# Half of a shared unit's down product behind the expert tiles, ScalarE's order at the first tiles, and the router weights among the tiles

## The chip, the cores and the metric

The kernel runs on one core of a Trainium2 chip. The metric is device time in microseconds for one execution of the whole program; lower is better. A core has TensorE (matrix products and transposes into the accumulation banks `ps`), VectorE, ScalarE, GpSimd and SyncE (SP). They run side by side and wait for one another by semaphores. DMAs are issued from SP's, ScalarE's and GpSimd's queues.

## The reference

A small vision tower in float32 on 576 tokens (16 images of 36 patches, width 256). After patch embedding, two attention layers and two dense feed-forward layers comes a mixture of experts, and only this last layer is touched by the change:

```python
logits = x_flat @ gate_w.T
scores = jax.nn.softmax(logits, axis=-1)
_, topk_ids = jax.lax.top_k(scores, 2)
w = scores * one_hot(topk_ids, 8).sum(axis=1)
gu = jnp.einsum('nh,eih->nei', x_flat, experts_gate_up)     # 8 experts, 2 * 352 wide
g, u = (gu[..., :352], gu[..., 352:])
h = jax.nn.silu(g) * u
expert_out = jnp.einsum('nei,ehi->neh', h, experts_down)
out = jnp.einsum('neh,ne->nh', expert_out, w)
shared = silu(x_flat @ shared_gate_w.T) * (x_flat @ shared_up_w.T) @ shared_down_w.T   # 704 wide
shared_weight = jax.nn.sigmoid(x_flat @ shared_expert_gate_w.T)
out = out + shared_weight * shared
h = h + out
```

## The kernel before

Products that must be close to float32 are made of three matmuls (`exact`, lines 1706 to 1708): each operand is split into an upper part (fp32r) and the remainder, and upper x upper, lower x upper and upper x lower are summed in one bank. So every weight and every activation of this layer is split first: ScalarE copies the upper part (`wslot`, `hhi`, `xT_hi`, `hT_hi`), and VectorE or GpSimd subtracts to get the lower one.

Ten blocks of weights are loaded in the order of `LOADS`: loads 0 and 1 are the two units of 352 into which the shared expert is cut, loads 2 to 9 the eight experts. Each load is two DMAs, 704 KB of gate/up weights and 384 KB of down weights (`load_weights`), into one of eight slots. SP issues loads 0 to 6, ScalarE loads 7, 8 and 9, since these go to slots that are in use until then. ScalarE's `split_weights(j, part)` waits until both DMAs of load j have landed, whichever part it splits. GpSimd makes the lower parts of loads 0 to 5, VectorE those of 6 to 9.

The layer runs in three stages.

1. Shared gate/up: twelve steps (two units, two halves of 288 tokens, three chunks of the 352 features). In each, TensorE makes gate and up, ScalarE the silu, VectorE the product `hraw` (L1608). Between the steps TensorE and VectorE do the routing: top two experts, the place of each token in its expert's rows, and the table that tells which tile belongs to which expert. GpSimd scatters each token's row to its places in `xd` in DRAM. Then comes the down product of the first shared unit: six groups of 96 tokens, nine matmuls each (`shared_down(0, g)`), which VectorE adds into `acc`, weighted by the shared expert's sigmoid `swt`. `swt` and the weights `wts` of the two chosen experts come from `route_weights` (L1518 to L1530), which VectorE runs just ahead of the product of the last shared step.
2. Sixteen expert tiles of 128 rows. In step t TensorE turns the rows of tile t+1 (L2287), makes tile t's gate/up (`tile_up`, 12 matmuls of 352 columns), turns tile t-1's hidden values (L2318) and makes tile t-2's down product. ScalarE and VectorE give `xT_hi` and `xT_lo`, the silu and the product `hp`, `hT_hi` and `hT_lo`; ScalarE copies the result to `yrow`, and GpSimd scatters it to `yd` in DRAM (L710). SP loads the row blocks `xrow` four tiles ahead into `ROW_SLOTS` = 12 slots. Turned rows go through one bank, 5, so the transposes of the next tile wait for `xT_lo` of the one ahead.
3. The down product of the second shared unit (six groups), added to `acc`; then SP loads the two expert rows of each token (`chosen`, three DMAs, issued once all of `yd` has landed), VectorE mixes them into `acc` with `wts` (L1671, four instructions for each of three chunks of 192 tokens), and SP stores three chunks.

Each engine runs its own list of instructions strictly in the order in which its block in the code issues them; no scheduler moves anything. The order is written by hand, in the loops shown here.

Of the kernel before, what the change touches and what calls it, by code (L numbers as in the profile page):

```python
# [40 lines left out]
TOK = IMGS * SEQ  # L41
# [33 lines left out]
SHARED_DOWNS = GROUPS  # L75
SHARED_BANK = ((5, 6, 7, 0, 1, 2), (0, 1, 2, 3, 5, 0))
# [8 lines left out]
ROW_SLOTS = 12  # L85
# [9 lines left out]
BLOCKS = len(LOADS)  # L95
RAW_SEMS = 5
# [3 lines left out]
DVE_LOW = ((6, 0), (6, 1), (7, 0), (8, 0), (7, 1), (9, 0), (8, 1), (9, 1))  # L100
# [71 lines left out]
def tower(nc, patches, w_proj, w_kqv, cols, consts, consts2, wp1, wp2, w1x, b1x, w2x, b2x, wo,  # L172
          qkv_w, kv_b, out_w, ffn_w1, ffn_w2, route_w, moe_gu, moe_down, out):
    with ExitStack() as ctx:
# [128 lines left out]
        with ExitStack() as reg:  # L303
# [15 lines left out]
        wraw = [at(f"wraw{s}", [128, WSLOT], 77888 + 4 * WSLOT * s) for s in range(EXP)]  # L319
        dn1_hi = at("dn1_hi", [128, DOWN], 56192, F32R)  # L320
# [5 lines left out]
        hid = [(at("hhi0", [128, MC, TOK], 21120, F32R), at("hlo0", [128, MC, TOK], 28032, F32R)),  # L326
               (at("hhi1", [128, MC, TOK], 37472, F32R), at("hlo1", [128, MC, TOK], 44384, F32R))]
        hraw = [at("hraw0", [128, MC, TOK], 28032), at("hraw1", [128, MC, TOK], 44384)]
# [3 lines left out]
        row_at = [223584 + 1056 * i for i in range(3)] + [74496 + 1056 * i for i in range(3)] + [64384]  # L332
        row_at += [65536 + 1056 * i for i in range(5)]
# [11 lines left out]
        hT_lo = at("hT_lo", [128, 2, MC, TILE], 24192, F32R)  # L345
        xT_hi = at("xT_hi", [128, 2, CH, TILE], 16512, F32R)
        xT_lo = at("xT_lo", [128, 2, CH, TILE], 18560, F32R)
        hp = at("hp", [128, 2, MOE_I], 31360)
        sil_t = at("sil_t", [128, 2, MOE_I], 34176)

        small_at = [71744]
# [31 lines left out]
        assert small_at[0] <= 74496  # L383
# [88 lines left out]
        def weight_part(j, part):  # L472

            s = LOADS[j][2]
# [3 lines left out]
            return wslot[:, s, lo:lo + n], wslot[:, s, hi:hi + n], wraw[s][:, lo:lo + n]  # L478

# [13 lines left out]
        def shared_out(e, g):  # L493
            return ps[0:RT, SHARED_BANK[e][g], 0:EMB]

# [218 lines left out]
        def _(act):  # L714
# [279 lines left out]
            def high_part(n):  # L994

                e, t, m = moe_step(n)
                r = MCH[m][1]
                act.wait_ge(S["h_mul"], n + 1)
                act.activation(hid[e][0][0:r, m, half(t)], hraw[e][0:r, m, half(t)], ACT.Copy).then_inc(S["h_hi"], 1)
# [23 lines left out]
            for n in range(UPS):  # L1023
# [59 lines left out]

            x_high(0)
            for t in range(TILES + 2):
                if t + 1 < TILES:
# [10 lines left out]
                if t < 2 * (BLOCKS - 7):  # L1097
                    split_weights(7 + t // 2, t % 2)

        @block.vector  # L1100
        def _(dve):
# [335 lines left out]
            def split_weights(j, part):  # L1437

                lo, hi, raw = weight_part(j, part)
                dve.wait_ge(S["w_hi"], 2 * j + part + 1)  # L1440
# [73 lines left out]
            def route_weights():  # L1514

                dve.wait_ge(S["r_exp"], HALVES)
                less = sel.rearrange("p t k c e -> p (t k c e)")[:, 0:HALVES * RC * (ROUTE + 1)]                    .rearrange("p (t c e) -> p t c e", t=HALVES, c=RC)
                dve.tensor_scalar(less[:, :, :, :], rex[:, :, :, :], -1.0, 1.0, ALU.mult, ALU.add)  # L1518
                link(dve.tensor_scalar(rtok[:, :, :, :], rex[:, :, :, :], 1.0, None, ALU.add))
                dve.tensor_scalar(swt[:, :].rearrange("p (t c) -> p t c", t=HALVES), less[:, :, :, EXP], 0.5, None, ALU.mult)  # L1520
# [56 lines left out]
            def shared_low(e, t):  # L1577
# [3 lines left out]
                for part, r in ((whole, 128), (tail, MCH[-1][1])):  # L1581
                    last = dve.tensor_tensor(hid[e][1][0:r, part, half(t)], hraw[e][0:r, part, half(t)],
                                             hid[e][0][0:r, part, half(t)].bitcast(F32), ALU.subtract)
# [14 lines left out]
            for n in range(UPS):  # L1598
# [9 lines left out]
                dve.tensor_tensor(hraw[e][0:r, m, half(t)], sil[0:r, n % 2, :], ps[0:r, up_slot(n)[1], 0:HT], ALU.mult)\  # L1608
# [3 lines left out]
                if n == UPS - 2:  # L1612
                    route_weights()

            def add_shared(e, g):

                dve.wait_ge(S["down_mm"] if e == 0 else S["last_mm"], g + 1)
                dve.scalar_tensor_tensor(out=acc[:, g, :], in0=shared_out(e, g), scalar=swt[:, g:g + 1],
                                         in1=acc[:, g, :], op0=ALU.mult, op1=ALU.add).then_inc(S["acc_done"], 1)

            dve.wait_ge(S["acc_copied"], HALVES)
            for g in range(GROUPS - 1):
                add_shared(0, g)
# [9 lines left out]
            def tile_product(t):  # L1633
# [4 lines left out]
                dve.tensor_tensor(hp[:, t % 2, :], sil_t[:, t % 2, :], ps[:, 1 + 2 * (t % 2), 0:MOE_I], ALU.mult)\  # L1638
# [11 lines left out]
            add_shared(0, GROUPS - 1)  # L1650
            for t in range(TILES + 1):
# [805 lines left out]
```

## Time and profile before

| | us |
|---|---|
| three runs | 308.94, 309.25, 309.27 (median 309.25) |
| profiled execution | 309.22 |
| its span, first to last instruction | 307.4 |
| TensorE busy | 285.2 (93%) |
| VectorE busy | 194.0 (63%) |
| ScalarE busy | 163.4 (53%) |
| GpSimd busy | 124.7 (41%) |

Busy time is the time in which an engine had at least one compute instruction running. Matmuls overlap, so their rows' durations add up to more than the time that passes; the distance from one start to the next is what one of them costs in a stream. The granted clock of TensorE is given as a share of 2.4 GHz; 0.50 is its lower level, 1.2 GHz. "Idle before" is what an engine waited just ahead of a row, with the instruction that released it. A DMA's row on a queue is its issue alone; its landing is given as the time from issue to the last byte.

### The profile page before, as it was taken

Reading aid. Unit: us, or ns where it says so; the run is one execution under the profiler, and the core shown is the slowest. Engines: PE = TensorE matmul, PEld = TensorE weight load, DVE = VectorE, ACT = ScalarE, POOL = GpSimd, SP = SyncE. Lnnn points to the kernel's source line nnn. Section 1 sums busy time; section 2 is a strip of 40 time slices with the busy share of each in tenths; the row PEclk is TensorE's granted clock in tenths of the full one; section 3 lists DMA queues with packets and bytes.
Section 4 is the critical chain, followed back from the end, with each engine's and each line's share of the span. In section 5 each row is a group of like instructions: output and inputs, shape, how many; then the busy total and the mean of one; then the engine's idle time right before and its main releaser. Section 6 shows DMA issues by size and latency. Waiting matters only on the chain.

```text
span 307.4 us, 6594 instructions
## 1 busy us (share of the span) xinstructions
PE 285.2 (93%) x2345; PEld 231.5 (75%) x2345; DVE 194.0 (63%) x432; ACT 163.4 (53%) x320; POOL 124.7 (41%) x128
## 2 busy tenths in 40 slices
PE   8898999999898999999999999899979999999990
PEld 5878876675443455766758988899979999999880
DVE  0754875553667414689978796687594877643336
ACT  3545747763672462657334766376835775444400
POOL 7186377430797002000000099957894133233220
PEclk9999999999999999999999999999997999999996
DMA  7999400006999951900003000192229522211144
GB/s 245 425 418 429 173 1 5 2 2 210 357 205 193 217 91 27 402 10 2 2 4 142 2 0 2 24 405 86 80 69 322 189 97 72 71 51 38 51 140 127
DMA packets 24031, 41.39 MB, mean 135 GB/s; under 512 B 8032, under 2 KB 17864, under 8 KB 23488
## 3 DMA queue, kind: packets, MB, share of 16 engines
q1 hardware_dynamic: 15328, 34.11, 34.1%
q10 hardware_dynamic: 7024, 3.37, 5.5%
q0 software_dynamic: 1648, 3.50, 3.5%
q8 instruction: 20, 0.33, 0.4%
q14 instruction: 11, 0.09, 0.1%
HBM read 30.78 MB, written 10.19 MB: 133 GB/s over the span
## 4 chain that ended last, share of the span: by engine, by line
PE 70%; DVE 13%; ACT 7%; issue 4%; DMA 2%; SPq 2%; DVEq 1%; ACTq 0%
PE ps L1706 11%; PE ps L1708 10%; PE ps L1707 10%; PE ps L1686 4%; PE ps L1692 3%; PE ps L1700 3%; PE ps L1918 3%; PE ps L1949 3%; PE ps L1791 3%; PE ps L1805 3%; PE ps L1769 2%; PE ps L1682 2%; DMA X<-patches 2%; PE ps L2318 2%; DVE acc L1671 2%
## 5 line engine op out<-in xcount | busy, mean ns | idle before, releaser
L668 POOL TENSOR_TENSOR wslot<-wraw,wslot 128x352 fp32r<-128x352 f32 (+1 forms) x34 | 34.3, 1008 | 2.5
L710 POOL DMA_INDIRECT yd<-yrow,xrow x16 | 17.8, 1111 | 42.1 <-ACT yrow L1082 42.1
L684 POOL CAST rows<-cst 96x6 uint32<-96x6 f32 x2 | 0.3, 192 | 54.0 <-DVE xlo L1135 54.0
L938 ACT ACTIVATE wslot<-wraw 128x1408 fp32r<-128x1408 f32 (+1 forms) x19 | 21.2, 1121 | 1.9 <-issue 1.9
L1706 PE MATMUL ps<-wslot,xT_hi 128*128 x64 | 21.9, 343 | 0.0
L1708 PE MATMUL ps<-wslot,xT_hi 128*128 x64 | 20.6, 323 | 0.0
L1707 PE MATMUL ps<-wslot,xT_lo 128*128 x64 | 20.6, 323 | 0.0
L1918 PE MATMUL ps<-w1a,xn 128*64 x32 | 15.6, 605 | 0.6 <-issue 0.6
L1638 DVE TENSOR_TENSOR hp<-sil_t,ps 128x352 f32<-128x352 f32 x16 | 8.3, 520 | 12.3 <-PE ps L1708 8.6
L1918 PE MATMUL ps<-w1s,xn 128*64 128x512 f32 x32 | 15.6, 605 | 0.0
L1949 PE MATMUL ps<-w2a,hgT 128*64 x64 | 15.5, 385 | 0.0
L1949 PE MATMUL ps<-w2s,hgT 128*64 128x256 f32 x64 | 15.5, 385 | 0.0
L1706 PE MATMUL ps<-xhi,wslot 128*128 128x288 f32 (+1 forms) x48 | 15.3, 319 | 0.0
L1706 PE MATMUL ps<-wslot,hT_hi 128*128 (+1 forms) x48 | 14.8, 309 | 0.2 <-DVE hT_lo L1646 0.2
L697 POOL DMA_INDIRECT xd<-rows,place x12 | 11.5, 960 | 6.8 <-issue 5.9
L1708 PE MATMUL ps<-xlo,wslot 128*128 128x288 f32 (+1 forms) x48 | 14.1, 294 | 0.0
L1707 PE MATMUL ps<-xhi,wslot 128*128 128x288 f32 (+1 forms) x48 | 14.1, 294 | 0.0
L1074 ACT ACTIVATE hT_hi<-ps 128x384 fp32r<-128x384 f32 x16 | 7.9, 492 | 11.0 <-PE ps L2318 11.0
L1682 PE MATMUL ps<-pad 128*128 128x256 f32 x44 | 12.7, 436 | 1.1 <-POOL pad L569 1.1
L724 ACT ACTIVATE sq<-xc 128x576 f32<-128x576 f32 x10 | 6.8, 683 | 12.8 <-DVE xc L1113 12.6
L1708 PE MATMUL ps<-wslot,hT_hi 128*128 (+1 forms) x48 | 13.4, 280 | 0.0
L1707 PE MATMUL ps<-wslot,hT_lo 128*128 (+1 forms) x48 | 13.4, 280 | 0.0
(296 smaller groups left out, 943.4 us busy)
## 6 DMA issues: line engine op xcount, KB each, us to landing
xd<-pad SPq DMA_DIRECT2D x1, 6144.0 KB, 39.2
wraw<-moe_gu SPq DMA_DIRECT2D x7, 704.0 KB, 5.9
w1a<-w1x SPq DMA_DIRECT2D x1, 4096.0 KB, 16.0
w2a<-w2x SPq DMA_DIRECT2D x1, 4096.0 KB, 24.9
wraw<-moe_down SPq DMA_DIRECT2D x6, 384.0 KB, 5.7
wraw<-moe_gu ACTq DMA_DIRECT2D x3, 704.0 KB, 5.0
xrow<-xd SPq DMA_DIRECT2D x16, 128.5 KB, 2.1
fw<-ffn_w SPq DMA_DIRECT2D x2, 1024.0 KB, 10.4
```

What stands on the lines that cost most here:

```text
L668: pool.tensor_tensor(lo[:, piece], raw[:, piece], hi[:, piece].bitcast(F32), ALU.subtract)\
L697: pool.indirect_dma_start(xd, bass.IndirectOffsetOnAxis(place[:, t, k, c:c + 1], 0), tok_rows[t][:, k, c, :], None).then_inc(x_out[t], 16)
L710: pool.indirect_dma_start(yd, bass.IndirectOffsetOnAxis(xrow[t % ROW_SLOTS][:, EMB:EMB + 1].bitcast(U32), 0), yrow[:, t % 2, :], None).the ...
L938: act.activation(hi, raw, ACT.Copy).then_inc(S["w_hi"], 1)
L1682: pe.matmul(ps[:, bank, 0:EMB], pad[:, 0:128], pad[:, :], start=True, stop=True)
L1686: last = pe.matmul(ps[:, bank, 0:HT], w[:, k, 128 * m:128 * m + 128], x[:, k, half(t)], start=(k == 0), stop=(k == ks - 1))
L1692: last = pe.matmul(ps[:, NORM_BANK[k][t], 0:HT], ones_mean, src[:, c, half(t)], start=(c == 0), stop=(c == CH - 1))
L1706: pe.matmul(bank, whi, xh, start=first, stop=False)
L1707: pe.matmul(bank, wlo, xh, start=False, stop=False)
L1708: return pe.matmul(bank, whi, xl, start=False, stop=final)
L1918: pe.matmul(ps[64 * i:64 * i + 64, p % 2, :], xn[:, k, slot(2 * p + i)], up_weights(p, i, k), start=(k == 0), stop=False)
L1949: last = pe.matmul(ps[64 * i:64 * i + 64, 4, 0:EMB], hgT[:, p % 2, k, 64 * i:64 * i + 64], down_weights(p, i, k), start=False, stop=(k == ...
```

## The change

Six edits that belong together:

- Of the first shared unit's down product only groups 0 to 2 (the first half of the tokens) stay ahead of the tiles (`shared_early`, banks 6, 7, 4). Groups 3 to 5 are made behind the tiles, in one sum with the second unit's (`shared_late`: groups 0 to 2 nine matmuls, groups 3 to 5 eighteen).
- The slot of the first unit's weights is given to load 9 by then, so its down weights are loaded a second time, in ScalarE's tile step 2, to a place of their own (`dn0_raw`), copied by ScalarE in step 6 and split by VectorE in step 8. Room for this comes from the row slots, 7 instead of 12, and from other places for `hp`, `sil_t` and `hT_lo`.
- ScalarE serves the rows of tile 0 before it issues load 7, and those of tile 1 before load 8 and before the down part of load 6 is split. The gate/up part of load 6 is split before the last `hhi`. Load 9 is issued behind load 7's first split instead of ahead of it.
- VectorE's `route_weights` is cut in two: `swt` stays where it was, the expert weights are made in its tile step 10.
- VectorE serves tile 0's `xT_lo` before it adds any group to `acc`.
- At the end VectorE mixes chunk 0 after the adds of groups 0 to 3, chunk 1 after group 4's, chunk 2 after group 5's, where it had made all adds first.

On ScalarE, at the turn from the shared units to the tiles. `wraw_53`, `_56`, `_57`, `_55` are the raw weights of loads 6, 7, 8 and 9; `raw_in2` is the semaphore of load 7's DMAs. Before:

```order
L999 ACTIVATE hhi_66<-hraw_69 96x288 [waits h_mul]
L483 DMA wraw_56<-moe_gu 128x1408 [waits x_out0,gu_mm]
L484 DMA wraw_56<-moe_down 128x768
L483 DMA wraw_57<-moe_gu 128x1408
L484 DMA wraw_57<-moe_down 128x768
L938 ACTIVATE wslot<-wraw_53 128x1408 [waits raw_in1]
L938 ACTIVATE wslot<-wraw_53 128x768 [waits raw_in1]
L1060 ACTIVATE xT_hi<-ps 128x256 [waits x_t] x2
L1067 ACTIVATE sil_t<-ps 128x352 [waits gu_mm]
L483 DMA wraw_55<-moe_gu 128x1408 [waits down_mm]
L484 DMA wraw_55<-moe_down 128x768
L938 ACTIVATE wslot<-wraw_56 128x1408 [waits raw_in2]
```

After:

```order
L1064 ACTIVATE xT_hi<-ps 128x256 [waits x_t]
L494 DMA wraw_56<-moe_gu 128x1408 [waits x_out0,gu_mm]
L495 DMA wraw_56<-moe_down 128x768
L1064 ACTIVATE xT_hi<-ps 128x256 [waits x_t]
L494 DMA wraw_57<-moe_gu 128x1408
L495 DMA wraw_57<-moe_down 128x768
L949 ACTIVATE wslot<-wraw_53 128x768 [waits raw_in1]
L1071 ACTIVATE sil_t<-ps 128x352 [waits gu_mm]
L949 ACTIVATE wslot<-wraw_56 128x1408 [waits raw_in2]
L494 DMA wraw_55<-moe_gu 128x1408 [waits down_mm]
L495 DMA wraw_55<-moe_down 128x768
L1064 ACTIVATE xT_hi<-ps 128x256 [waits gu_mm,x_t]
```

Both `xT_hi` now stand apart, each ahead of a load; the split of load 7's gate/up part (128x1408 from `wraw_56`) follows the first silu as before, and load 9 is behind it. The third `xT_hi` is behind this split in both.

On VectorE, at the end of the shared units. `sel`, `rex`, `rsum`, `wts` belong to the router weights, `hraw` is the product of the last shared step, `xT_lo` belongs to the tiles. Before:

```order
L1522 RECIPROCAL sel<-sel 96x6 [waits dve_step]
L1523 TENSOR_TENSOR rex<-rtok,sel 96x6x8 [waits dve_step]
L1524 TENSOR_TENSOR rex<-rtok,sel 96x6 [waits dve_step]
L1525 TENSOR_REDUCE rsum<-rex 96x6 [waits dve_step]
L1527 RECIPROCAL wts<-rsum 96x3 [waits dve_step]
L1527 RECIPROCAL wts<-rsum 96x3
L1530 TENSOR_TENSOR wts<-rex,wts 96x3 [waits dve_step]
L1530 TENSOR_TENSOR wts<-rex,wts 96x3
L1608 TENSOR_TENSOR hraw_69<-sil,ps 96x288 [waits gu_mm,silu,dve_step]
L1618 SCALAR_TENSOR_TENSOR acc<-ps,swt,acc 96x256 [waits down_mm,acc_copied]
L1618 SCALAR_TENSOR_TENSOR acc<-ps,swt,acc 96x256 [waits down_mm] x4
L1630 TENSOR_TENSOR xT_lo<-ps,xT_hi 128x256 [waits xt_hi]
```

After:

```order
L1540 TENSOR_SCALAR sel<-rex 96x60 [waits r_exp]
L1541 TENSOR_SCALAR swt<-sel 96x6 [waits dve_step]
L1633 TENSOR_TENSOR hraw_72<-sil,ps 96x288 [waits gu_mm,silu,dve_step]
L1669 TENSOR_TENSOR xT_lo<-ps,xT_hi 128x256 [waits xt_hi]
L1643 SCALAR_TENSOR_TENSOR acc<-ps,swt,acc 96x256 [waits down_mm,acc_copied]
L1643 SCALAR_TENSOR_TENSOR acc<-ps,swt,acc 96x256 [waits down_mm] x2
L1669 TENSOR_TENSOR xT_lo<-ps,xT_hi 128x256 [waits xt_hi]
L1677 TENSOR_TENSOR hp_95<-sil_t,ps 128x352 [waits gu_mm,silu]
L1461 TENSOR_TENSOR wslot<-wraw_53,wslot 128x1408 [waits w_hi]
```

Only two of the router's rows are left ahead of `hraw`; the three adds to `acc` come behind the first `xT_lo`, where five of six came ahead of it.

The diff, cut to its core (places in memory and the new axis of `hid` and `hraw` left out):

```diff
+EARLY_BANK = (6, 7, 4)
+LATE_BANK = (0, 1, 2, 3, 5, 4)
-ROW_SLOTS = 12
+ROW_SLOTS = 7
-DVE_LOW = ((6, 0), (6, 1), (7, 0), (8, 0), (7, 1), (9, 0), (8, 1), (9, 1))
+DVE_LOW = ((6, 0), (6, 1), (7, 0), (8, 0), (7, 1), (9, 0), (8, 1), (9, 1), (LATE, 1))
...
@@ ScalarE
+            split_weights(6, 0)
             high_part(UPS - 1)
-            act.wait_ge(S["gu_mm"], gate_up(n, 1))
-            act.wait_ge(x_out[0], 16 * TOP * RC)
-            load_weights(act, 7)
-            load_weights(act, 8)
-            split_weights(6, 0)
-            split_weights(6, 1)
...
             x_high(0)
+            act.wait_ge(S["gu_mm"], gate_up(UPS - 1, 1))
+            act.wait_ge(x_out[0], 16 * TOP * RC)
+            load_weights(act, 7)
+            x_high(1)
+            load_weights(act, 8)
+            split_weights(6, 1)
             for t in range(TILES + 2):
-                if t + 1 < TILES:
+                if 1 <= t < TILES - 1:
                     x_high(t + 1)
                 if t < TILES:
                     tile_silu(t)
-                if t == 0:
-                    act.wait_ge(S["down_mm"], GROUPS)
-                    load_weights(act, 9)
...
                 if t < 2 * (BLOCKS - 7):
                     split_weights(7 + t // 2, t % 2)
+                if t == 0:
+                    act.wait_ge(S["down_mm"], SHARED_DOWNS)
+                    load_weights(act, 9)
+                if t == 2:
+                    act.wait_ge(x_out[1], 16 * TOP * RC)
+                    act.dma_start(dn0_raw[:, :], moe_down[0]).then_inc(raw_in[LATE % RAW_SEMS], 16)
+                if t == 2 * (BLOCKS - 7):
+                    split_late()
@@ VectorE
                 if n == UPS - 2:
-                    route_weights()
+                    shared_weights()
...
+            def mix(c):
+                dve.wait_ge(S["acc_done"], RC + 2 * c + 2)
+                dve.wait_ge(y_in[c], 16)
...
             x_low(0)
-            add_shared(0, GROUPS - 1)
+            dve.wait_ge(S["acc_copied"], HALVES)
+            for g in range(RC):
+                add_shared(g)
...
-                if t == 8:
+                if t == 9:
                     shared_low(1, 1)
-            dve.wait_ge(S["acc_done"], GROUPS)
-            for g in range(GROUPS):
-                add_shared(1, g)
-            dve.wait_ge(S["acc_done"], 2 * GROUPS)
-            for c in range(RC):
-                dve.wait_ge(y_in[c], 16)
...
+                if t == 10:
+                    route_weights()
+            dve.wait_ge(S["acc_done"], RC)
+            for g in range(4):
+                add_late(g)
+            mix(0)
+            add_late(4)
+            mix(1)
+            add_late(5)
+            mix(2)
@@ TensorE
+            def shared_late(g):
...
+                t, rows = g // RC, group(g % RC)
+                units = (1,) if t == 0 else (0, 1)
+                for e in units:
+                    lower, upper, _ = weight_part(1 if e else LATE, 1)
+                    for m, (_, r) in enumerate(MCH):
+                        o = EMB * m
+                        last = exact(shared_out(LATE_BANK[g]), hid[e][0][0:r, t, m, rows], hid[e][1][0:r, t, m, rows],
+                                     upper[0:r, o:o + EMB], lower[0:r, o:o + EMB],
+                                     e == units[0] and m == 0, e == units[-1] and m == MC - 1)
+                last.then_inc(S["last_mm"], 1)
...
-            for g in range(GROUPS - 1):
-                shared_down(0, g)
+            shared_early(0)
+            shared_early(1)
             turn_rows_in(0)
-            shared_down(0, GROUPS - 1)
+            shared_early(2)
...
             for g in range(GROUPS):
-                shared_down(1, g)
+                shared_late(g)
```

## Rows read from the trace of the kernel before

**Rows 1.** the page, its part on the chain that ended last, by engine

```profile
PE 70%; DVE 13%; ACT 7%; issue 4%; DMA 2%; SPq 2%; DVEq 1%; ACTq 0%
```

**Rows 2.** stretches: us, TensorE busy (count), granted clock, DMA share, GB/s

```profile
224.00:238.00 14.00, 12.24 (x85) 0.88 0.63 213
230.00:231.00 1.00, 1.00 (x9) 0.93 0.30 39
233.00:234.00 1.00, 1.00 (x7) 0.50 1.00 406
```

**Rows 3.** timeline of TensorE: start, us, operation [idle before <-releaser]

```profile
224.80 0.28 PE L1706 MATMUL ps<-wslot,hhi 128*96 128x256 f32 x1
...
225.86 0.29 PE L1706 MATMUL ps<-wslot,hhi 128*96 128x256 f32 x1
...
229.91 0.36 PE L1706 MATMUL ps<-wslot,hhi 128*96 128x256 f32 x1 [1.76 <-DVE hraw L1608]
```

**Rows 4.** timeline of VectorE, around the router weights

```profile
224.56 0.57 DVE L1518 TENSOR_SCALAR sel<-rex 96x60 f32<-96x60 f32 x1
...
225.27 0.86 DVE L1520 TENSOR_SCALAR swt<-sel 96x6 f32<-96x6 f32 x1
...
229.40 0.45 DVE L1608 TENSOR_TENSOR hraw<-sil,ps 96x288 f32<-96x288 f32 x1
```

**Rows 5.** timeline of TensorE, tiles and first late group

```profile
239.89 0.41 PE L2287 MATMUL ps<-cst,xrow 128*128 128x128 f32 x2 [0.16 <-DVE xT_lo L1630]
...
242.13 0.49 PE L2318 MATMUL ps<-cst,hp 128*128 128x128 f32 x3
...
243.53 0.38 PE L2287 MATMUL ps<-cst,xrow 128*128 128x128 f32 x2
...
278.86 0.38 PE L2287 MATMUL ps<-cst,xrow 128*128 128x128 f32 x2
...
292.58 0.28 PE L1706 MATMUL ps<-dn_hi,hhi 128*96 128x256 f32 x1
```

**Rows 6.** timeline of ScalarE and its DMA queue, load 7 and its split

```profile
229.95 0.34 ACTq L483 DMA_DIRECT2D wraw<-moe_gu  x1
...
237.19 1.38 ACT L938 ACTIVATE wslot<-wraw 128x1408 fp32r<-128x1408 f32 x1 [0.41 <-issue]
238.48 0.37 ACT L1060 ACTIVATE xT_hi<-ps 128x256 fp32r<-128x256 f32 x1
```

**Rows 7.** tile `wraw`: load 7's two DMAs, then load 8's second

```profile
DMA to landing us min/median/max: 4.0/4.0/4.0
...
DMA to landing us min/median/max: 4.6/4.6/4.6
...
DMA to landing us min/median/max: 6.4/6.4/6.4
```

**Rows 8.** tile `xrow`: first row load, then those of 234 to 238 us

```profile
DMA to landing us min/median/max: 2.1/2.1/2.1
...
DMA to landing us min/median/max: 3.6/4.8/6.0
```

**Rows 9.** timeline of VectorE, tile step and mixing

```profile
275.00 0.56 DVE L1646 TENSOR_TENSOR hT_lo<-ps,hT_hi 128x384 fp32r<-128x384 f32 x1 [0.27 <-ACT hT_hi L1074]
276.21 0.42 DVE L1630 TENSOR_TENSOR xT_lo<-ps,xT_hi 128x256 fp32r<-128x256 f32 x1 [0.66 <-ACT xT_hi L1060]
...
299.65 5.20 DVE L1671 SCALAR_TENSOR_TENSOR acc<-chosen,wts,acc 96x256 f32<-96x256 f32 x12
```

**Rows 10.** timeline of SP's DMA queue, the `chosen` loads

```profile
295.92 1.32 SPq L558 DMA_DIRECT2D chosen<-yd  x3
```

**Rows 11.** tile `chosen`, the first of its three loads

```profile
DMA to landing us min/median/max: 3.6/3.6/3.6
```

**Rows 12.** timeline of GpSimd, tile 0's output scatter

```profile
244.90 1.25 POOL L710 DMA_INDIRECT yd<-yrow,xrow  x1 [10.40 <-ACT yrow L1082]
```

**Rows 13.** line 710, the scatters of 240 to 250 us

```profile
DMA to landing us min/median/max: 2.7/2.9/3.2
```

More of the change, by code:

```diff
@@ L95 @@
 BLOCKS = len(LOADS)
+LATE = BLOCKS
 RAW_SEMS = 5
@@ L331, in tower @@
         acc = at("acc", [RT, GROUPS, EMB], 217440)
-        row_at = [223584 + 1056 * i for i in range(3)] + [74496 + 1056 * i for i in range(3)] + [64384]
-        row_at += [65536 + 1056 * i for i in range(5)]
+        row_at = [223584 + 1056 * i for i in range(3)] + [74688 + 1056 * i for i in range(3)] + [36352]
         assert len(row_at) == ROW_SLOTS
@@ L472, in weight_part @@
         def weight_part(j, part):
+            if j == LATE:
+                return dn0_lo[:, :], dn0_hi[:, :], dn0_raw[:, :]
             s = LOADS[j][2]
@@ L998, in high_part @@
                 act.wait_ge(S["h_mul"], n + 1)
-                act.activation(hid[e][0][0:r, m, half(t)], hraw[e][0:r, m, half(t)], ACT.Copy).then_inc(S["h_hi"], 1)
+                act.activation(hid[e][0][0:r, t, m, :], hraw[e][0:r, t, m, :], ACT.Copy).then_inc(S["h_hi"], 1)
             def route_exp(t):
@@ L1581, in shared_low @@
                 for part, r in ((whole, 128), (tail, MCH[-1][1])):
-                    last = dve.tensor_tensor(hid[e][1][0:r, part, half(t)], hraw[e][0:r, part, half(t)],
-                                             hid[e][0][0:r, part, half(t)].bitcast(F32), ALU.subtract)
+                    last = dve.tensor_tensor(hid[e][1][0:r, t, part, :], hraw[e][0:r, t, part, :],
+                                             hid[e][0][0:r, t, part, :].bitcast(F32), ALU.subtract)
                 last.then_inc(S["h_lo"], 1)
@@ L1607, in _ @@
                     dve.wait_ge(S["x_turned"], 2)
-                dve.tensor_tensor(hraw[e][0:r, m, half(t)], sil[0:r, n % 2, :], ps[0:r, up_slot(n)[1], 0:HT], ALU.mult)\
+                dve.tensor_tensor(hraw[e][0:r, t, m, :], sil[0:r, n % 2, :], ps[0:r, up_slot(n)[1], 0:HT], ALU.mult)\
                    .then_inc(S["h_mul"], 1)
@@ L1612, in _, with add_shared, add_late @@
                 if n == UPS - 2:
-                    route_weights()
-            def add_shared(e, g):
-                dve.wait_ge(S["down_mm"] if e == 0 else S["last_mm"], g + 1)
-                dve.scalar_tensor_tensor(out=acc[:, g, :], in0=shared_out(e, g), scalar=swt[:, g:g + 1],
+                    shared_weights()
+            def add_shared(g):
+                dve.wait_ge(S["down_mm"], g + 1)
+                dve.scalar_tensor_tensor(out=acc[:, g, :], in0=shared_out(EARLY_BANK[g]), scalar=swt[:, g:g + 1],
                                          in1=acc[:, g, :], op0=ALU.mult, op1=ALU.add).then_inc(S["acc_done"], 1)
-            dve.wait_ge(S["acc_copied"], HALVES)
-            for g in range(GROUPS - 1):
-                add_shared(0, g)
+            def add_late(g):
+                dve.wait_ge(S["last_mm"], g + 1)
+                dve.scalar_tensor_tensor(out=acc[:, g, :], in0=shared_out(LATE_BANK[g]), scalar=swt[:, g:g + 1],
+                                         in1=acc[:, g, :], op0=ALU.mult, op1=ALU.add).then_inc(S["acc_done"], 1)
+            def mix(c):
+                dve.wait_ge(S["acc_done"], RC + 2 * c + 2)
+                dve.wait_ge(y_in[c], 16)
+                for k in range(TOP):
+                    for g in (2 * c, 2 * c + 1):
+                        last = dve.scalar_tensor_tensor(out=acc[:, g, :], in0=chosen[:, g, k, :], scalar=wts[:, k, g:g + 1],
+                                                        in1=acc[:, g, :], op0=ALU.mult, op1=ALU.add)
+                    if k < TOP - 1:
+                        link(last)
+                last.then_inc(S["mixed"], 1)
             def x_low(t):
@@ L1659, in _ @@
                     split_weights(*DVE_LOW[t])
-                if t == 8:
+                if t == 9:
                     shared_low(1, 1)
-            dve.wait_ge(S["acc_done"], GROUPS)
-            for g in range(GROUPS):
-                add_shared(1, g)
-            dve.wait_ge(S["acc_done"], 2 * GROUPS)
-            for c in range(RC):
-                dve.wait_ge(y_in[c], 16)
-                for k in range(TOP):
-                    for g in (2 * c, 2 * c + 1):
-                        last = dve.scalar_tensor_tensor(out=acc[:, g, :], in0=chosen[:, g, k, :], scalar=wts[:, k, g:g + 1],
-                                                        in1=acc[:, g, :], op0=ALU.mult, op1=ALU.add)
-                    if k < TOP - 1:
-                        link(last)
-                last.then_inc(S["mixed"], 1)
+                if t == 10:
[8 more added lines that the diff above has]
+            mix(2)
         @block.tensor
@@ L2219, in shared_down @@
                     pe.wait_ge(norm_act[1], NORM_ACT["root", 5])
-                if e == 0 and g == RC:
-                    pe.wait_ge(S["h_mul"], UPS)
-                if e == 1 and g == GROUPS - 1:
-                    pe.wait_ge(S["acc_done"], GROUPS + 1)
-                lower, upper, _ = weight_part(e, 1)
+                if g == 2:
+                    pe.wait_ge(S["routed"], DONE["table", 1])
+                lower, upper, _ = weight_part(0, 1)
                 for m, (_, r) in enumerate(MCH):
```

82 lines of the change are left out of this document (51 added, 31 removed).

## The prediction

> **What bounds the kernel now.** I read first the chain that ended last [rows 1]: 70% of it is TensorE's, so what lengthens or shortens TensorE's own row of work moves the end. Next the table of stretches [rows 2]: 224 to 238 us, where the shared units end and the expert tiles begin, got a mean clock of 0.88. Everything that the change touches starts at 224.80 us, where the first shared down product follows the last gate/up product back to back. TensorE's rows from there [rows 3] show a group of nine matmuls in 1.06 us (224.80 to 225.86) and, after three such groups, a wait of 1.76 us for VectorE's product `hraw`, until 229.91. About 1 us after TensorE resumes its clock goes from 2.4 to 1.2 GHz: 0.93 granted in 230 to 231 us, 0.50 in 233 to 234. A mean of 0.88 over 14 us is 1.7 us of full speed lost, or 3.4 us at the lower level. The tiles then repeat every 3.53 us (ten of them from 243.53 to 278.86), and the first late shared group starts at 292.58 us [rows 5].
>
> The sum is made against the profiled execution, 309.22 us for a span of 307.4 us, so 1.8 us lie outside the span. The median of the runs shown is 309.25 us, the same within 0.03.
>
> **Router weights.** Before, ten kinds of VectorE steps from 224.56 us, most of them each waiting for the one ahead, hold `hraw` of the last shared step back until 229.40 us [rows 4]. After, only the two of L1518 and L1520 stand there, 0.57 and 0.86 us, so `hraw` starts near 226.0. No shared down product waits for it any more; the first to need it is the first tile's gate/up at about 228.5. So TensorE's 1.76 us wait goes, and what preceded the fall of the clock with it. The other steps come in VectorE's tile step 10. Such a step (here from `hT_lo` at 275.00 on) is free at 275.56 and takes up the next `xT_lo` at 276.21 [rows 9]; TensorE wants that by 278.86, so with its own 0.42 us and 0.14 of handover there are 2.7 us of room. The steps cost at most 3.5 us (229.40 less L1520's end at 226.13, and 0.2 for L1519), which is 0.8 too much. How they run without GpSimd's weight splits beside them, which were on there and are over in step 10, no row shows; below, they fit the room and cost nothing. I take 0.
>
> **Head of the tiles, TensorE.** Three of the six groups of the first shared unit stay: 224.80 + 2 x 1.06 = 226.92 for the first rows' transposes (0.14), then the third group to 228.12. The first rows, asked for at 224.5, took 2.1 us [rows 8] and are in, hidden. `xT_hi` on ScalarE and `xT_lo` on VectorE take 0.42 us each, done at 228.16, just behind the third group. Tile 0's gate/up runs 2.0 us from about 228.5 (239.89 to 242.13 is one with its transposes [rows 5]) to 230.54, tile 1's from 230.7 to 232.7, the turn of tile 0's hidden rows to 232.94. With no other wait TensorE would begin tile step 2, the transposes of tile 3's rows, at 233.1; before it did at 239.89. That is 6.8 us earlier: 3 x 1.06 = 3.2 of moved groups, 1.76 of wait, 1.6 of clock and 0.2 of small gaps.
>
> **Head of the tiles, ScalarE: a wait put in.** Step 2 needs `xT_lo` of tile 2, that needs `xT_hi` of tile 2, and this stands on ScalarE behind the split of load 7's gate/up half, which waits for both DMAs of load 7. Before, load 7 was issued at 229.95 and 0.37 later, its DMAs took 4.0 and 4.6 us, so it was in after 4.97, at 234.92, and the split began at 237.19, 2.3 us after the data [rows 6, 7]. Now load 7 is issued behind tile 0's `xT_hi`, near 227.4, the split is in line for it after tile 0's silu, near 230.9, and ScalarE stands until the data are in. Load 8's second DMA took 6.4 us [rows 7], 6.8 with the 0.37, as an upper bound for load 7. Its own 4.97 was without a row load beside it; now those of tiles 3 to 5 are, 128.5 KB each, 0.3 us at the 406 GB/s of 233 to 234 us [rows 2], and row loads did stretch from 2.1 to 6.0 us beside weight loads [rows 8]. I take 4.97 + 2 x 0.3 = 5.6, near load 7's own rows: in at 233.0. The split holds the next `xT_hi` back 1.29 us (237.19 to 238.48 [rows 6]), and with 0.42 + 0.42 + 0.14 TensorE begins step 2 at 235.25 instead of 233.1: a wait of 2.1 us. Queued behind the split are also load 9 (issued while the split runs, free), tile 1's silu and tile 0's `hT_hi`, all done before TensorE's products of step 2 are. Kept at this point: 239.89 - 235.25 = 4.64 us.
>
> The Trainium skill (DMA: Bandwidth & Descriptors, "Issuing engines are not separate DMA queues") says that DMAs of every issuing engine run on the same 16 DMA engines and interleave. The stretched row load above agrees. It speaks against this order of ScalarE's work: by the rule the row loads cost load 7 the 0.6 us taken here, and if SP's loads were free of ScalarE's the sum would be 0.6 us lower.
>
> **Through the tiles.** The same instructions in the same order. New beside them: the reload of the first unit's down weights (384 KB, in step 2), a ScalarE copy and a VectorE split of 128x768 in steps 6 and 8. Steps with splits of 128x1408, 1.38 us on ScalarE [rows 6], kept the 3.53 us of the rest, so 0; 0.3 if the cover failed. Moving load 6's first split ahead of the last `hhi` fills ScalarE where it was idle: 0, and if it were late, it is 1.3 us before an `xT_hi` that needs ScalarE at 227.3 only. Seven row slots for twelve: 0, priced as a rival.
>
> **The end.** TensorE has nine group lengths after 292.58 instead of six, 9.5 us instead of 6.4. But the end was not TensorE's alone. The first `chosen` load, issued at 295.92, took 3.6 us, so it was in at 299.5, 6.9 us after 292.58, and the mixing, 12 instructions in 5.20 us, began at 299.65 [rows 9 to 11]. Nothing in that chain moves against the last tile. VectorE now mixes chunk 0 from that moment, adds group 4, mixes chunk 1, adds group 5, mixes chunk 2: 6.97 + 5.20 + two adds at 0.43 = 13.0 us after the first late group, against 12.27 before (304.85). By TensorE alone it would be 9.54 + 0.3 + 0.43 + 1.73 = 12.0. The later binds: +0.75 us, and -0.3 where the `chosen` load came early enough.
>
> **Sum.** -4.64 + 0.75 = -3.9 us: 309.22 - 3.9 = 305.3 us.
>
> **Rivals.** (A) *The new wait costs the clock again.* For: the one long wait of TensorE amid its work, 1.76 us, was followed by 1.2 GHz, and 2.1 is longer. Against: the fall came about 1 us after that wait was over, so it is no part of the wait itself and need not follow this one. 3.4 us at half speed: +1.7, 307.0. (B) *Load 7 is in sooner, or isn't waited for.* With 4.97 us 304.7; with no wait 309.22 - 6.8 + 0.75 = 303.2. (C) *Given back.* Load 7 in after 6.8 (+1.2), the clock falls (+1.7): 308.2; with 0.8 for the router's steps 309.0, no change. (D) *Slower, by the seven row slots.* The row load of tile t now waits until tile t-7's output has landed. From the end of its down product (243.53 for tile 0 [rows 5]) to its scatter at 244.90 [rows 12] and 2.7 to 3.2 us of landing [rows 13] are 4.1 to 4.6 us; 0.5 of issue and the row load's 2.1 to 6.0 make 6.7 to 11.1, and there is room for three tiles, 10.6. Above 10.6 the period of nine tiles (7 to 15) becomes a third of that chain, and from 12.1 us on it costs 9 x 0.5 = 4.5 us: 309.8 and more. For it: the 6.0 us. Against: that load ran beside weight loads that are all in by then.
>
> **Chances.** The forecast 305.3 (own range 304.7 to 306.2) 0.46; A 0.24; B 0.16; C 0.08; D and other losses of its size 0.06. A change below 0.2%, 0.6 us, cannot be told from none here. Faster: 0.46 + 0.24 + 0.16 + half of C = 0.90; same: the other half of C and 0.01 of D, 0.05; slower 0.05. The range 303.3 to 307.9 leaves out C, D and the bottom of B.
>
> **What would show it.** TensorE goes from the last shared gate/up into the tiles with no wait for `hraw`; its longest wait in the stretch is for `xT_lo`, before the transposes of tile 3's rows, 1.5 to 3.3 us, with ScalarE's split of 128x1408 ahead of it and an idle ScalarE ahead of that. The period stays 3.53 us, and from the first late group to the last mix are 13 us. It is wrong if TensorE runs through that place without a wait, if the period changes, or if the last mixes wait for TensorE and not for the `chosen` load.

## The result, and the profile after

| | before | changed |
|---|---|---|
| median of 14 runs each, us | 309.4 | 307.0 |
| lowest and highest, us | 308.32, 310.73 | 305.27, 308.40 |
| profiled execution, us (span) | 309.22 (307.4) | 308.40 (306.6) |

The ratio is 0.9911, 95% interval 0.9893 to 0.9929, or 2.75 us of 309.4; the two medians are 2.4 us apart. The forecast was 305.3 us, -3.9; the direction and the range (303.3 to 307.9) held, the point was 1.7 us too low. The execution that was profiled is the slowest of the 14, so the first question is what it has that a usual one has not.

TensorE's waits from 222 us on (waited for: us in all, times, longest). The wait for `hraw` [rows 3] is gone, and the one for `xT_lo` is there:

```profile
PE ps L2343 <- DVE xT_lo L1669: 3.3, 1, 3.3
PE ps L2376 <- DVE hT_lo L1685: 0.2, 1, 0.2
PE ps L1744 <- DVE hT_lo L1685: 0.2, 1, 0.2
```

ScalarE and its DMA queue, which answer to [rows 6] (start, us, operation, idle before):

```profile
227.36 0.39 ACT L1064 ACTIVATE xT_hi<-ps 128x256 fp32r<-128x256 f32 x1 [0.26 <-PE ps L2343]
227.42 0.34 ACTq L494 DMA_DIRECT2D wraw<-moe_gu  x1
...
230.87 0.45 ACT L1071 ACTIVATE sil_t<-ps 128x352 f32<-128x352 f32 x1
234.28 1.38 ACT L949 ACTIVATE wslot<-wraw 128x1408 fp32r<-128x1408 f32 x1 [2.96 <-DMA wraw<-moe_down]
...
235.56 0.37 ACT L1064 ACTIVATE xT_hi<-ps 128x256 fp32r<-128x256 f32 x1
```

Load 7 is issued at 227.42, as taken, and is in at 234.28, 6.86 us later; ScalarE stands for 2.96 us. Behind it, TensorE (it answers to [rows 3, 5]):

```profile
224.81 0.28 PE L1744 MATMUL ps<-wslot,hhi 128*96 128x256 f32 x1
...
228.35 0.41 PE L2343 MATMUL ps<-cst,xrow 128*128 128x128 f32 x2
...
232.73 0.49 PE L2376 MATMUL ps<-cst,hp 128*128 128x128 f32 x3
236.53 0.44 PE L2343 MATMUL ps<-cst,xrow 128*128 128x128 f32 x2 [3.31 <-DVE xT_lo L1669]
...
241.74 0.38 PE L2343 MATMUL ps<-cst,xrow 128*128 128x128 f32 x2
```

Up to 232.73 it runs as worked out (the turn of tile 0's hidden rows was to end at 232.94). Then it waits 3.31 us, and step 2 takes 5.2 us (236.53 to 241.74) where a tile takes 3.53. The stretches say why (us, then busy time of TensorE, its weight loads, VectorE, ScalarE, GpSimd; granted clock, DMA share, GB/s):

```profile
236.00:237.00 1.00, 0.47 (x3) 0.44 (x4) 1.00 (x3) 1.00 (x3) 0.00 (x0) 0.89 1.11 371
237.00:238.00 1.00, 1.00 (x4) 1.00 (x5) 1.00 (x2) 0.67 (x2) 0.00 (x0) 0.50 0.94 274
239.00:240.00 1.00, 1.00 (x5) 1.00 (x5) 0.00 (x0) 0.39 (x1) 0.00 (x0) 0.50 0.52 208
```

TensorE is granted 1.2 GHz soon after it resumes, as in [rows 2]. So this execution shows the two losses of rival C together, the late load and the clock; C's price was 308.2 us, and it took 308.40.

VectorE: the router's steps in tile step 10, against [rows 4]:

```profile
270.16 0.18 DVE L1545 TENSOR_SCALAR rtok<-rex 96x60 f32<-96x60 f32 x1
...
271.33 0.17 DVE L1549 TENSOR_TENSOR rex<-rtok,sel 96x6 f32<-96x6 f32 x1
...
272.29 0.43 DVE L1669 TENSOR_TENSOR xT_lo<-ps,xT_hi 128x256 fp32r<-128x256 f32 x1
```

They take 2.1 us and TensorE has no wait there. The step on 96x6 that stands at L1549 now took 1.01 us in its old place beside GpSimd's weight splits, and 0.17 here, where GpSimd makes none. Its row in the kernel before:

```profile
227.29 1.01 DVE L1524 TENSOR_TENSOR rex<-rtok,sel 96x6 f32<-96x6 f32 x1
```

The Trainium skill (SBUF — State Buffer, "Who interferes with whom") says that a VectorE instruction with two inputs in SBUF contends with a GpSimd instruction that reads SBUF; this pair of durations agrees.

The end, TensorE's first late group at 290.78, then VectorE, against [rows 9 to 11]:

```profile
290.78 0.28 PE L1744 MATMUL ps<-dn_hi,hhi 128*96 128x256 f32 x1
```

```profile
294.18 0.48 DVE L1649 SCALAR_TENSOR_TENSOR acc<-ps,swt,acc 96x256 f32<-96x256 f32 x1 [0.58 <-PE ps L1746]
296.30 0.48 DVE L1649 SCALAR_TENSOR_TENSOR acc<-ps,swt,acc 96x256 f32<-96x256 f32 x1 [1.65 <-PE ps L1746]
297.90 1.79 DVE L1658 SCALAR_TENSOR_TENSOR acc<-chosen,wts,acc 96x256 f32<-96x256 f32 x4 [1.12 <-DMA chosen<-yd]
299.62 0.47 DVE L1649 SCALAR_TENSOR_TENSOR acc<-ps,swt,acc 96x256 f32<-96x256 f32 x1
...
302.22 1.79 DVE L1658 SCALAR_TENSOR_TENSOR acc<-chosen,wts,acc 96x256 f32<-96x256 f32 x4
```

The mixing starts on the `chosen` load, 7.12 us after the first late group, and ends 13.23 us after it; 13.0 were forecast.

### The profile page after: what moved, and what is told of

It reads as the page before. It is cut to its first block, busy times and chain, and to the rows that moved or that the text cites. A ratio compares the mean times of both kernels' runs of the same rounds, so it can differ in the third digit from the quotient of the medians.

```text
span 306.6 us, 6602 instructions
## 1 busy us (share of the span) xinstructions
PE 284.7 (93%) x2345; PEld 231.9 (76%) x2345; DVE 193.3 (63%) x430; ACT 163.9 (53%) x321; POOL 126.0 (41%) x128
## 4 chain that ended last, share of the span: by engine, by line
PE 67%; DVE 11%; ACT 8%; DMA 6%; issue 5%; SPq 2%; DVEq 1%; ACTq 1%; POOL 0%; POOLq 0%
PE ps L1744 10%; PE ps L1745 9%; PE ps L1746 9%; PE ps L1724 4%; PE ps L1730 3%; PE ps L1738 3%; PE ps L1956 3%; PE ps L1987 3%; PE ps L1829 3%; PE ps L1843 3%; PE ps L1807 2%; PE ps L1720 2%; DMA wraw<-moe_down 2%; DMA X<-patches 2%; PE ps L2376 2%
## 5 line engine op out<-in xcount | busy, mean ns | idle before, releaser
L679 POOL TENSOR_TENSOR wslot<-wraw,wslot 128x352 fp32r<-128x352 f32 (+1 forms) x34 | 35.5, 1045 | 2.5
L1744 PE MATMUL ps<-wslot,xT_hi 128*128 x64 | 22.7, 355 | 0.0
L1745 PE MATMUL ps<-wslot,xT_lo 128*128 x64 | 21.3, 333 | 0.0
L1746 PE MATMUL ps<-wslot,xT_hi 128*128 x64 | 21.2, 332 | 0.0
```

The lines of the kernel that those rows point to most:

```text
L679: pool.tensor_tensor(lo[:, piece], raw[:, piece], hi[:, piece].bitcast(F32), ALU.subtract)\
L1744: pe.matmul(bank, whi, xh, start=first, stop=False)
L1745: pe.matmul(bank, wlo, xh, start=False, stop=False)
L1746: return pe.matmul(bank, whi, xl, start=False, stop=final)
```

## The experiments

Theory 1: the new loss is ScalarE's wait for load 7 inside tile step 0, and it costs what TensorE waits, plus 1.7 us where the clock falls behind it. Rivals: load 8, issued 1.4 us behind load 7, is what stretches it; the tiles or the tail lose the time. Each kernel was timed in five rounds beside the kernel before, but for the last. They ran on three chips, where the kernel before took 310.57 (experiments 1 to 4), 309.46 (5, 6, 8 and 9) and 309.55 us (7 and 10 to 12), so ratios are compared.

**1. router_alone.** The kernel before with the router's steps alone moved:

```diff
-                    route_weights()
+                    shared_weights()
...
+                if t == 10:
+                    route_weights()
```

> The kernel before with one edit: swt stays ahead of the last shared product, the other router steps go to VectorE's tile step 10. Theory 1 (the 1.76 us wait of TensorE for hraw and the low clock behind it are the router weights' doing, and load 7, issued before tile 0's rows are served, is in before its split is in line): both go, nothing takes their place, 309.2 - 1.76 - 1.6 = 305.9 us, which is below the whole change's 307.0. Theory 2 (the fall of the clock has another cause and stays): 307.5. Theory 3 (the wait for load 7 comes here too, since everything moves 3.3 us towards it): load 7 issued at 226.9, its split in line at 233.9, in only if it takes less than 7.0 us: 306 to 307, with a wait of TensorE for xT_lo in the trace.

Measured: 305.88 us, ratio 0.984 (0.9806 to 0.9874). The wait of 1.76 us is gone and the clock stays full from 224 to 244 us. Load 7 is issued at 226.00 and its split begins at 233.98; ScalarE does not wait for the data:

```profile
226.00 0.34 ACTq L483 DMA_DIRECT2D wraw<-moe_gu  x1
...
233.98 1.38 ACT L938 ACTIVATE wslot<-wraw 128x1408 fp32r<-128x1408 f32 x1 [0.43 <-issue]
```

The time is the 305.9 us of theory 1. But the kernel before took 310.57 us on this chip, so the gain is 4.7 us, where theory 1's two terms make 3.4; what gives the rest is open. One edit of the six gives 1.6%, no less than all together (0.9911), though on another chip. So the other five bring nothing net, or bring and lose.

**2. split7_step1.** The changed kernel with load 7's first split one tile step later, beside its second, and load 9 behind both:

```diff
-                if t < 2 * (BLOCKS - 7):
+                if t == 1:
+                    split_weights(7, 0)
+                if 1 <= t < 2 * (BLOCKS - 7):
...
-                if t == 0:
+                if t == 1:
```

> The changed kernel with load 7's first split moved from ScalarE's tile step 0 to step 1 (both parts there), load 9 issued behind it. Theory 1 (TensorE's 3.3 us wait is ScalarE standing for load 7's data): the wait for xT_lo goes; what is late next are the rows of tile 3, in at 233.9 in the changed kernel's trace against 233.1 wanted: a wait of about 0.8 us for the row load, clock full, 308.4 - 2.5 - 1.7 = 304.2 us against the changed kernel's profiled 308.4, and 303.5 to 304.5 in the median. Theory 2 (the row loads are the real bound at this place and come as late as load 7): the wait stays over 2.5 us, only its releaser is the row load, 306 to 307.

Measured: 303.87 us, ratio 0.9787 (0.975 to 0.9824), better than the kernel before and, across chips, than the changed one; load8_behind (experiment 3), which is close to the changed kernel, had 0.9909 on this chip. All that is left of the wait is 0.3 us, for a row load:

```profile
233.69 0.44 PE L2345 MATMUL ps<-cst,xrow 128*128 128x128 f32 x2 [0.31 <-DMA xrow<-xd]
```

The clock stays full and the first late group starts at 286.32 us, 2.97 us ahead of router_alone's 289.29. The tail is 0.43 us longer, which leaves 2.5: the difference of the two profiled executions (306.08 and 303.58); the medians on that chip are 2.0 apart. So the five other edits do pay together, and the wait had hidden it. The 2.97 us are close to the 3.2 of the three groups that moved behind the tiles; that half of the down product alone would pay is not shown, since the mixing between the late adds came with it (experiment 9). Rivals that put the loss in the tiles or the tail fall.

**3. load8_behind.** Load 8 goes behind load 7's first split:

```diff
-            load_weights(act, 8)
...
                 if t == 0:
+                    load_weights(act, 8)
                     load_weights(act, 9)
```

> The changed kernel with load 8 issued behind load 7's first split instead of ahead of it. Theory 1a (load 7 takes 6.9 us instead of 4.97 because load 8 runs beside it): both of its DMAs land within 5.2 us, TensorE's wait is 1.5 to 1.8 us, 306 us. Theory 1b (it is the row loads beside it): 6.5 us or more, the wait stays above 3 us, 307. In either case load 8 lands about 7 us after its issue, near 241, when its split is in line at 242.

Measured: 308.02 us, ratio 0.9909 (0.9878 to 0.994), no better than the change. Load 8 is not issued until load 7 is in, and still load 7 takes 6.40 us, near theory 1b's 6.5:

```profile
227.58 0.34 ACTq L494 DMA_DIRECT2D wraw<-moe_gu  x1
227.95 0.46 ACTq L495 DMA_DIRECT2D wraw<-moe_down  x1
233.98 1.38 ACT L949 ACTIVATE wslot<-wraw 128x1408 fp32r<-128x1408 f32 x1 [3.52 <-DMA wraw<-moe_down]
```

TensorE waits 3.49 us, and its clock is 0.58 in 236 to 240 us. So load 8 is not needed for a late load 7. That it is the row loads, as theory 1b has it, is not shown: no run took them away.

**4. split7_step1_load8.** Experiment 2, with load 8 also behind tile 0's silu (`if t == 0: load_weights(act, 8)`).

> Load 7's splits in step 1 and load 8 issued behind tile 0's silu (about 2.2 us later than in the changed kernel). If load 8 is what holds the rows of tile 3 back (landing 6.0 us after issue), they land within 3 us of issue at 227.9, near 231, and TensorE runs through with no wait over 0.5 us: 303.2 + 0 to 0.5, the best of the four. If the rows are held back by load 7 itself, as in the kernel with the splits in step 1 alone: 304.

Measured: 304.11 us, ratio 0.9778 (0.9734 to 0.9821), the same as experiment 2 within the intervals. No wait is over 0.2 us, but the first mix came 8.0 us after the first late group (6.7 in split7_step1), with the `chosen` load landing late. The rows of tile 3 took 5.0 us to land, against 5.4 in split7_step1, and not the 3 that were expected without load 8: it isn't what holds them back.

**5. whole_again.** The changed kernel unchanged, on the second chip.

> The changed kernel once more, as the measure for the other three on this chip and as a second look at load 7. Theory 1: the wait before tile 3's rows follows load 7's landing, which differs from execution to execution (5.2 to 6.9 us after the first issue in the four traces so far that have it behind tile 0's rows), so the wait is between 1.6 and 3.5 us and the time between 305 and 308.5. Theory 2 (6.9 us is what this order always gives): wait 3.3 us again, clock low behind it, 308.

Measured: 306.03 us, ratio 0.9899 (0.9868 to 0.993). Its profiled execution took 305.07 us, and there load 7 is in after 5.12 us:

```profile
227.50 0.35 ACTq L494 DMA_DIRECT2D wraw<-moe_gu  x1
...
232.62 1.38 ACT L949 ACTIVATE wslot<-wraw 128x1408 fp32r<-128x1408 f32 x1 [1.54 <-DMA wraw<-moe_down]
```

```profile
234.87 0.41 PE L2343 MATMUL ps<-cst,xrow 128*128 128x128 f32 x2 [1.54 <-DVE xT_lo L1669]
```

```profile
236.00:240.00 4.00, 4.00 (x31) 3.98 (x30) 3.62 (x5) 2.26 (x5) 0.25 (x2) 1.00 0.83 307
```

The same program waits 1.54 us instead of 3.31, and the clock stays at 1.00. The first late group starts at 287.51, 3.27 us earlier than in the first profile: 1.66 us of it by the time TensorE resumes, 1.6 by the clock.

**6. filled_wait** and **7. filled_ten.** Matmuls that nothing uses stand in the wait, 20 in one and 10 in the other:

```diff
+                if t == 2:
+                    for _ in range(20):
+                        pe.matmul(ps[:, 7, 0:128], ident, ident, start=True, stop=True)
```

> The changed kernel with 20 matmuls of 128 columns (identity by identity, into bank 7, results unused) ahead of the transposes of tile 3's rows, about 2.4 us of work in the time in which TensorE waits. Theory 1 (the clock falls because TensorE stands still there): TensorE's wait shrinks to about 1 us, the clock stays at 2.4 GHz through 224 to 244 us, 1.7 us less than the changed kernel in executions where it fell: 0.5 to 1.7 us less in the median. Theory 2 (the low clock has nothing to do with the wait): clock low all the same, time the same or longer.

> The filled kernel with 10 matmuls instead of 20; 20 took 4.47 us, twice what was planned, and ran 2.3 us past the point at which xT_lo was ready. Ten take 2.2 us, from 232.9 to 235.2, about where load 7's data let TensorE go on. Theory 1 (waits of 1.8 us and more cost the low clock behind them, in a part of the executions): time equal to the changed kernel or up to 1 us less in the median, its slowest executions (low clock) gone, the clock full in the trace. Theory 2 (the filler only delays): 0 to 0.5 us more.

Measured: 309.1 us, ratio 0.9993 (0.9967 to 1.0018), and 306.12 us, ratio 0.9865 (0.9825 to 0.9905). The twenty took 4.47 us, two records each, 0.22 us for one, so they overfilled a wait of 2 us by more than 2, and cost 3.1 us against whole_again. In its trace the clock is full from 224 to 244 us. The ten took 2.40 us: no wait, the clock full from 224 to 244 us. The time is that of the change itself on that chip (0.9891, experiment 11) within the intervals, so filling gives no gain that can be told. In both traces load 7 was late (5.6 and 5.8 us), TensorE did not stand still and the clock did not fall, which is what theory 1 says; one trace of each is all there is.

**8. router_back.** The changed kernel with the router's steps at their old place (`route_weights()` behind `shared_weights()`).

> The changed kernel with the router steps back in their old place, ahead of the last shared product. hraw is ready at 229.4 instead of 226.2; ScalarE's last hhi stands behind it and tile 0's xT_hi behind that, and load 7 behind that: 229.9 instead of 227.4. Theory 1: TensorE waits about 2.5 us for tile 0's xT_lo and then again for load 7 near 236.5 to 239, 2.5 us later than in the changed kernel: 309.5 to 311, no faster than the kernel before. Theory 2 (the router steps cost only their 1.76 us, and are hidden beside the wait for load 7): 307 to 308.

Measured: 308.56 us, ratio 0.9974 (0.9946 to 1.0001). TensorE's waits:

```profile
231.22 0.66 PE L2342 MATMUL ps<-cst,xrow 128*128 128x128 f32 x2 [2.88 <-DVE xT_lo L1670]
237.69 0.41 PE L2342 MATMUL ps<-cst,xrow 128*128 128x128 f32 x2 [0.18 <-DVE xT_lo L1670]
```

The steps hold tile 0's rows back, the wait grows from 1.76 to 2.88 us since there are three groups fewer ahead of it, and the clock falls (0.88 in 228 to 232, 0.69 in 232 to 236). The second wait shrinks to 0.18, for load 7 is in after 5.05 us and less is ready to wait. So without the router's move the rest is worth 0.3%, not told from nothing. The time lies between the two theories' figures (307 to 308, 309.5 to 311), since only the first of theory 1's two waits came.

**9. adds_first.** All six late additions ahead of the mixing:

```diff
-            for g in range(4):
+            for g in range(GROUPS):
                 add_late(g)
-            mix(0)
-            add_late(4)
-            mix(1)
-            add_late(5)
-            mix(2)
+            for c in range(RC):
+                mix(c)
```

> The changed kernel with all six late adds ahead of the mixing, as before. TensorE's last late group ends 9.5 us after the first one's start, the add 0.3 + 0.48 behind it, and then 5.2 us of mixing: 15.5 us from the first late group to the last mix instead of 13.2. Theory 1 (mixing runs from the landing of chosen, beside TensorE's last groups): +2.3 us. Theory 2 (the end is TensorE's alone): +3.5 us, the mixing after the last add and none of it hidden before. Theory 3 (it is the chosen loads' alone): no change.

Measured: 309.28 us, ratio 0.9986 (0.9958 to 1.0014). The first late group starts at 287.41, and the mixing waits for TensorE's last group:

```profile
297.18 0.48 DVE L1649 SCALAR_TENSOR_TENSOR acc<-ps,swt,acc 96x256 f32<-96x256 f32 x1 [1.65 <-PE ps L1743]
297.58 5.19 DVE L1658 SCALAR_TENSOR_TENSOR acc<-chosen,wts,acc 96x256 f32<-96x256 f32 x12
```

The end is 15.36 us after the first late group, against 13.18 in whole_again. So the interleaving is worth 2.2 us in the traces, theory 1's 2.3. The medians are 3.25 us apart (309.28 and 306.03); the 1 us more is not explained. Without the interleaving the change would be no gain.

**10. own_semaphore.** The first split of load 7 waits for its gate/up DMA alone:

```diff
-            dma.dma_start(weight_part(j, 0)[2], moe_gu[b]).then_inc(raw_in[j % RAW_SEMS], 16)
+            dma.dma_start(weight_part(j, 0)[2], moe_gu[b]).then_inc(raw7_in if j == 7 else raw_in[j % RAW_SEMS], 16)
...
+                if j == 7 and part == 0:
+                    act.wait_ge(raw7_in, 16)
+                else:
+                    act.wait_ge(raw_in[j % RAW_SEMS], 32 * (j // RAW_SEMS + 1) - (16 if j == 7 else 0))
```

> The changed kernel, its order untouched, but load 7's gate/up DMA counts on a semaphore of its own and the first split waits for that alone, not for the down half too. Theory 1 (ScalarE stands for load 7's slower second DMA): the split starts 4.1 to 5.0 us after the issue at 227.4, so at 231.5 to 232.4, TensorE's wait before tile 3's rows is 0.5 to 1.5 us or ends with the rows' own landing, no fall of the clock: 304 to 305, 1 to 2 us below the changed kernel on the same chip. Theory 2 (the wait is for the row loads, which land no earlier than load 7): the wait keeps its length with the row load as releaser, and the gain is under 0.5 us.

Measured: 304.09 us, ratio 0.9804 (0.9763 to 0.9844).

```profile
231.82 1.38 ACT L953 ACTIVATE wslot<-wraw 128x1408 fp32r<-128x1408 f32 x1 [0.75 <-DMA wraw<-moe_gu]
```

```profile
234.43 0.41 PE L2347 MATMUL ps<-cst,xrow 128*128 128x128 f32 x2 [1.10 <-DVE xT_lo L1673]
```

The order of the work is that of the change, and all six of its times are below all six of the changed kernel on that chip (303.56 to 304.88 against 304.94 to 308.54). That agrees with the wait as the cause. It is weaker evidence than experiment 2, for the wait of the changed kernel's trace on that chip (experiment 11) is only 0.35 us longer:

```profile
236.54 0.41 PE L2343 MATMUL ps<-cst,xrow 128*128 128x128 f32 x2 [1.45 <-DVE xT_lo L1669]
```

Of the 2.5 us between these two profiled executions 1.7 are a low clock at another place, near 80 us.

**11. whole_third** (the changed kernel) and **12. before_again** (the kernel before, one execution), on the third chip.

> The changed kernel on the chip of this call, as the measure for the two others: 305 to 308. If load 7 lands within 5.3 us of its issue in the profiled execution, TensorE's wait is under 1.7 us and its clock stays full; if after 6 us or more, the wait is over 2.4 us and the clock falls behind it.

> The kernel before, profiled a second time. Its wait of 1.76 us for hraw hangs on VectorE's router steps and on no transfer, so it is 1.7 to 1.8 us again; if the clock falls behind it again, the 1.7 us of half speed belong to the kernel before as a rule, if not, to some of its executions.

Measured: 306.72 us, ratio 0.9891 (0.9842 to 0.9941), and 310.25 us. In whole_third load 7 is in after 5.0 us, TensorE waits 1.45 us, and the clock does not fall there. It falls at another place, which the change doesn't touch:

```profile
80.00:84.00 4.00, 3.81 (x11) 0.83 (x11) 1.44 (x2) 1.08 (x2) 3.46 (x3) 0.58 1.13 318
```

filled_ten's profiled execution has the same (0.59), and is the slowest of its seven (308.95 us). In before_again the wait is 1.76 us again and the clock falls behind it again (0.82 in 228 to 232, 0.75 in 232 to 236).

## Why the prediction was right, and where its number was off

**The router's steps: right.** The 1.76 us wait went, no other came in step 10, and the steps cost nothing there (2.1 us against 2.7 of room; the bound was 3.5).

**TensorE's head: right.** It was ready for step 2 at about 233.0 us (forecast 233.1), and nothing in the tiles changed: from 245.28 to 248.81 is one tile, 3.53 us. Rival D, the seven row slots, isn't seen in any run.

**ScalarE's wait for load 7: right in mechanism, with a price that isn't one number.** The step took 5.6 us from issue to the data. Measured, for load 7 or the same place: 4.97 [rows 6, 7], 5.0, 5.05, 5.12, 5.17 (adds_first), 5.6 (filled_wait), 5.8 (filled_ten), 6.40 (load8_behind) and 6.86 us (the first profile). 5.6 is inside the spread, but the first profile has 1.3 us more, and passes 6.8, the upper bound from load 8's second DMA. What makes one execution's load slower stays open. Load 8 isn't needed for it. SP's row loads of that stretch are slow as well: those of tiles 3 and 4 took 6.0 and 6.8 us to land in the first profile, the first ones 2.1. By the Trainium skill (DMA: Bandwidth & Descriptors, "Issuing engines are not separate DMA queues") queues of all engines share the same 16 DMA engines; the slow row loads on another queue agree, but no run took them away.

**The clock: the step that failed.** The forecast put a wait of 2.1 us into TensorE's work and took the clock behind it as full, with rival A at 0.24. Its one row spoke the other way: 1.76 us had been followed by 1.2 GHz. The argument against, that the fall came about 1 us after the wait and so need not follow the next one, was wrong. Rows of all traces: behind waits of 1.76 (twice), 2.88, 3.31 and 3.49 us the clock fell; behind 1.61, 1.54, 1.45, 1.10 and 0.3 it did not. No trace has a wait between 1.76 and 2.88, but 2.1 lies above the shortest that was followed by a fall. So for the wait that was forecast rival A's 307.0 was the likelier time, and A was priced right: 1.7 us were lost in the first profile. Where it stayed full behind this wait, in whole_again and whole_third, the wait was 1.5 us and not 2.1. The length of a wait isn't all of it: at 80 us the clock fell in two of the fourteen traces behind waits of 0.78 and 0.33 us (filled_ten) and 0.78 and 0.48 us (whole_third).

How often it falls is known only roughly. An execution without a trace has its mean clock alone; 3.4 us at the lower level take 0.006 off it (1.7 us in 305). Of the 30 executions of the changed kernel 15 have a mean clock of 0.992 or less, with a median of 307.2 us; the other 15 have 305.7. Of the 12 of split7_step1 and own_semaphore, with the same end and waits of 0.3 and 1.1 us, none is at 0.992 or less. But this is no count of falls behind load 7: whole_third's fall is at 80 us, filled_ten's trace with that same fall has 0.993, filled_wait, with no wait in its trace, has 5 of 12 at 0.992 or less, and the mean also holds the low clock behind TensorE's last product (0.50 from 299.4 us on in whole_again), when it has no work left. So it is an indication, not shown, that the median of 307.0 is that of a mixture, near the forecast 305.3 in one half and near rival A's 307.0 in the other.

**The tail: right.** 13.23 and 13.18 us against 13.0; the chunks of mixing took 1.79 us, not 1.73. The profiled 305.07 us of whole_again is within 0.3 us of the forecast, in part by luck: its wait was 0.6 us shorter than forecast.

**What stays open:** why load 7 takes between 5.0 and 6.9 us, what decides where else in the kernel the clock falls, and, but for the mixing, how much each of the five other edits gives.

## What to carry to other kernels

When work ahead of a wait is moved away, the wait comes nearer: work out where the next engine is in line for a load that is still under way, and put its use of that load one step later (here worth as much as the whole change again: 0.9787 against 0.9911 to 0.9891, on different chips). Where a forecast puts in a wait as long as one that a row shows with the clock falling behind it, put the fall into the sum, and its absence among the rivals. Time the cheapest edit alone: one of six gave no less than all.

## What the runs showed of the hardware that was not expected

- A wait of 1.76 us between long busy stretches was followed by 3.4 us at 1.2 GHz in both traces of the kernel before; one of 1.61 us was not, in one trace (adds_first).
- The same load of 1,088 KB, issued at the same place of the same program, was in after 5.0 to 6.9 us.
- One small step, `swt` (96x6), takes 0.17 us in router_alone and whole_again and 0.96 in the first profile, each time with GpSimd's weight splits running beside it:

```profile
225.26 0.17 DVE L1521 TENSOR_SCALAR swt<-sel 96x6 f32<-96x6 f32 x1
```

```profile
225.17 0.96 DVE L1541 TENSOR_SCALAR swt<-sel 96x6 f32<-96x6 f32 x1
```

All fourteen traces have it one way or the other. In five it takes 0.86 to 0.97 us and ends at most 0.03 us after the GpSimd split beside it, which takes 0.94 to 0.95. In the other nine it takes 0.17 us, and the split beside it takes 0.98 to 0.99. That fits one of the two waiting for the other, now this one and now that; what decides which is open.
